# Tiles without rows put first in the table of a mixture-of-experts kernel, and its output additions set between GpSimd's weight splits

## The chip, the cores and the metric

The kernel runs on one core of one Trainium2 chip. The metric is device time in microseconds (us) of one execution; the median of three runs before the change is 369.8 us (368.83 to 370.32).

## The reference

The input is 16 images with 32 text tokens each. The images are cut into 36 patches each, normalized and projected to 256 features, and a class token and the text are joined: 16 sequences of 69 tokens, 1104 tokens in all. One attention layer with a rotation of queries and keys follows, and then the feed-forward layer, which is what the change touches:

```python
h = h + attention(layernorm(h))
x = layernorm(h)
shared_out = gelu(x @ shared_up) @ shared_down          # 256 -> 1024 -> 256
probs = softmax(x @ router_w)                           # 8 experts
top_k_prob, top_k_idx = top_k(probs, 2)
for e in range(8):                                      # each of the same size as the shared one
    routed_out += gate[e] * (gelu(x @ routed_up[e]) @ routed_down[e])
return shared_out + routed_out + x (without the norm)
```

Each token goes to 2 of the 8 routed experts. The inputs are fixed, and they send 261, 332, 223, 188, 292, 449, 216 and 247 tokens to experts 0 to 7.

## The kernel before

**Stages.** Patches and attention come first. The shared expert follows on TensorE, and beside it VectorE works out the routing. Then a loop of 25 steps (`step`, L988 on TensorE) handles the routed experts.

**Tiles.** The pairs of token and expert are packed into tiles of 128 rows, each of one expert. An expert fills whole tiles, so the table has room for the worst case of 25 tiles (TILES). With these inputs the experts take 3, 3, 2, 2, 3, 4, 2 and 2 tiles, 21 in all. Tiles 21 to 24 have no rows: their lanes point to 128 spare rows behind the tokens, and they are computed like all others, with the last expert's weights. `rtab[:, 1, :]` holds the tiles of each expert, `rtab[:, 2, :]` (L1308, a running sum) the tile at which each expert ends. From the ends come the slots of the tokens (L1309 to L1316), the expert of each tile (L1341 to L1350), and `tend_int` (L1318), which GpSimd reads.

**TensorE.** In step s it transposes the rows of tile s+2, multiplies tile s+1 by its expert's upper matrix (after `w_ready` says that both halves of that expert's weights are there), transposes the hidden values of tile s, and multiplies those of tile s-1 by the lower matrix, which counts `ffn_done` up. VectorE then scales the result by the gate and writes it to `xy_all` (L1406), which counts `y_ready` up. The engine takes its instructions in this order.

**GpSimd** has one list of work in a fixed order, too:

- It turns the weights of each expert x (x = 0 is the shared one, x = 1 to 8 are experts 0 to 7) into a high and a low part, in two halves. A split of a half is one TENSOR_SCALAR (L385) and one TENSOR_TENSOR (L386). After it the next load into the staging buffer is issued (L375), of 1 MB; the loads run out with the second half of x = 7. The parts go into a ring of four places, so expert x takes the place of x-4. Before the first half of x = 5 to 8, GpSimd waits until all tiles of x-4 are done, `pool.wait_ge(ffn_done, tiles_before(x - RING) + 1)`.
- It gathers the rows of each tile from DRAM with an indirect DMA (`gather_rows`, L492). Thirteen come early, and the rest stand in pairs between the splits.
- It adds the result of each tile to the output in DRAM with an indirect DMA that accumulates (`add_rows`, L502). Two tiles of different experts can hold the same token, so before the addition of tile t GpSimd waits for the completion of the additions of all tiles before its expert's first (`additions`, worked out at L1353 to L1358; at least one addition in any case). The four tiles without rows share the spare rows, so each of them waits for all that come before it.

In this kernel all 25 additions stand behind the last split:

```python
            pool.wait_ge(r_additions, 1)
            add_rows(0, TILES)
```

SyncE moves gathered rows to TensorE's buffer, and waits for the last addition at the end.

Of the kernel before, what the change touches and what calls it, by code (L numbers as in the profile page):

```python
# [9 lines left out]
ALU = mybir.AluOpType  # L10
# [3 lines left out]
P = 128  # L14

NB, NPATCH, NTXT, D, F, NE = 16, 36, 32, 256, 1024, 8
# [29 lines left out]
TILES = (2 * T - 1) // P + NE  # L46
CAP = -(-T // P)
RING = 4
# [3 lines left out]
NX = NE + 1  # L52
GROUPS_OF = [-(-min(SN * (q + 1), T) // GT) for q in range(NSG)]
FREE_ROWS = 13
# [8 lines left out]
def fusion_layer(nc, patches, txt, cls_token, cls_pos, ln1_gb, tok_w, tok_bias, ln2_g, ln2_b,  # L63
# [5 lines left out]
    def sb(name, shape, dt=F32, where=ctx, side="left"):  # L69
        return where.enter_context(nc.sbuf_tensor(name, shape, dt, side=side))  # L70

    def sem(name):
        return ctx.enter_context(nc.semaphore(name))
# [5 lines left out]
    with ctx:  # L79
# [6 lines left out]
        stage = sb("stage", [P, 2, UPW])  # L86
        rsm = sb("rsm", [P, 8, NT])
        rtab = sb("rtab", [P, 4, NE])
        etab = sb("etab", [P, TILES])
        ecmp = sb("ecmp", [P, TILES * NE])  # L90
        eplace = sb("eplace", [1, TILES], I32)
        ekeep = sb("ekeep", [1, 2, TILES])
        ytab = sb("ytab", [1, 2, TILES])
# [44 lines left out]
        n = KP * D  # L138
# [97 lines left out]
        r_additions = sem("r_additions")  # L236
# [125 lines left out]
        def _(pool):  # L362
# [7 lines left out]
            def load_weights(n):  # L370

                if n < 2 * NX:
                    if n >= 2:
                        pool.wait_ge(w_free, n - 1)
                    pool.dma_start(stage[:, n % 2, :], (w_up, w_dn)[n % 2][n // 2, :, :]).then_inc(w_in[n % 2], 16)  # L375

            def tiles_before(x):

                return pool.value_load(tend_int[0:1, x - 1:x], min_val=0, max_val=TILES)

            def split(x, part, c0, c1):

                pool.wait_ge(w_in[part], 16 * (x + 1))
                hi, lo = (ring[:, x % RING, v, UPW * part + c0:UPW * part + c1] for v in range(2))
                link(nc.gpsimd.tensor_scalar(hi, stage[:, part, c0:c1], 1.0, 0.0, ALU.mult, ALU.add))  # L385
                return nc.gpsimd.tensor_tensor(lo, stage[:, part, c0:c1], hi.bitcast(F32), ALU.subtract)  # L386

            def turn_done(x):

                pool.wait_ge(w_free, 2 * x + 2)  # L390
                pool.sem_inc(w_ready, 4)

            def prepare_half(x, part):

                if x > RING and part == 0:

                    pool.wait_ge(ffn_done, tiles_before(x - RING) + 1)
                    pool.sem_inc(slot_free, 1)
                elif x in (RING - 1, RING) and part == 0:

                    pool.wait_ge(ffn_done, 1)
                split(x, part, 0, UPW).then_inc(w_free, 1)
                if part == 1:
                    turn_done(x)
                load_weights(2 * x + part + 2)
# [82 lines left out]
            def gather_rows(t0, t1):  # L488
                for t in range(t0, t1):
                    if t >= 4:  # L490
                        pool.wait_ge(rows_in[t % 4], 16 * (t // 4))
                    pool.indirect_dma_start(  # L492
                        xy_all[:, t, :], None, xn_d,
                        bass.IndirectOffsetOnAxis(ap=dest[:, t:t + 1].bitcast(U32), axis=0)).then_inc(rows_in[t % 4], 16)

            def add_rows(t0, t1):
                for t in range(t0, t1):
                    if t >= 1:
                        pool.wait_ge(y_out, pool.value_load(additions[0:1, t:t + 1], min_val=16, max_val=16 * TILES))  # L499
                        pool.sem_inc(rows_free, 1)  # L500
                    pool.wait_ge(y_ready, t + 1)
                    pool.indirect_dma_start(out, bass.IndirectOffsetOnAxis(ap=dest[:, t:t + 1].bitcast(U32), axis=0),  # L502
                                            xy_all[:, t, :], None, compute_op=ALU.add).then_inc(y_out, 16)
# [11 lines left out]
            prepare_half(3, 0)  # L515
            prepare_half(3, 1)
            pool.wait_ge(base_out, 16 * (NSG + 1))
            gather_rows(FREE_ROWS, FREE_ROWS + 2)
            prepare_half(4, 0)
            gather_rows(FREE_ROWS + 2, FREE_ROWS + 4)  # L520
            prepare_half(4, 1)
            gather_rows(FREE_ROWS + 4, FREE_ROWS + 6)


            t = FREE_ROWS + 6
            for x in range(RING + 1, NX):
                for part in range(2):
                    prepare_half(x, part)
                    n = min(t + 2, TILES)
                    gather_rows(t, n)  # L530
                    t = n
            pool.wait_ge(r_additions, 1)
            add_rows(0, TILES)


        @block.scalar
# [505 lines left out]
        def _(dve):  # L1042
            v = nc.vector
            link_count = [0]

            def link(ins):

                link_count[0] += 1
                ins.then_inc(s_dve, 1)
                dve.wait_ge(s_dve, link_count[0])  # L1050
# [224 lines left out]
            for k in range(2):  # L1275
# [8 lines left out]
                if k == 0:  # L1284

                    link(v.scalar_tensor_tensor(out=rout[:, 3, :], in0=pick, scalar=-2.0, in1=pk,
                                                op0=ALU.mult, op1=ALU.add))
# [18 lines left out]
                                 small[:, S_THR:S_THR + CAP].unsqueeze(1).to_broadcast([P, NE, CAP]), ALU.is_gt))  # L1306
            link(v.tensor_reduce(rtab[:, 1, :], c3, AX.X, ALU.add))
            link(v.tensor_tensor_scan(rtab[:, 2, :], small[:, S_ONE:S_ONE + NE], rtab[:, 1, :], 0.0, ALU.mult, ALU.add))  # L1308
            link(v.tensor_tensor(rtab[:, 3, :], rtab[:, 2, :], rtab[:, 1, :], ALU.subtract))  # L1309
            link(v.tensor_scalar(rtab[:, 3, :], rtab[:, 3, :], float(P), None, ALU.mult))  # L1310
            link(v.tensor_tensor(n3(rout[:, 5, :]), n3(ps[:, 6, 0:NE * NT]),
# [2 lines left out]
            for k in range(2):  # L1314
# [10 lines left out]
                                        op0=ALU.mult, op1=ALU.add))  # L1325
# [26 lines left out]
            tile_no = small[0:1, S_TILE:S_TILE + TILES]  # L1352
            link(v.tensor_tensor(e3[0:1], e3[0:1], rtab[0:1, 2, :].unsqueeze(1).to_broadcast([1, TILES, NE]), ALU.mult))  # L1353
            link(v.tensor_reduce(ytab[:, 0, :], e3[0:1], AX.X, ALU.max))
            link(v.scalar_tensor_tensor(out=ytab[:, 1, :], in0=tile_no, scalar=rtab[0:1, 2, NE - 1:NE], in1=tile_no,
                                        op0=ALU.is_ge, op1=ALU.mult))
            link(v.tensor_tensor(ytab[:, 0, :], ytab[:, 0, :], ytab[:, 1, :], ALU.max))
            v.tensor_scalar(additions[:, :], ytab[:, 0, :], 1.0, 16.0, ALU.max, ALU.mult).then_inc(r_additions, 1)  # L1358

# [104 lines left out]
```

## Time and profile before

| | |
|---|---|
| median of 3 runs | 369.8 us (368.83 to 370.32) |
| the profiled execution, device time | 369.48 us |
| its span, first to last instruction | 367.5 us |
| TensorE busy | 312.1 us, 85% |
| GpSimd busy | 200.6 us, 55% |
| VectorE busy | 160.8 us, 44% |
| ScalarE busy | 155.1 us, 42% |
| mean granted TensorE clock | 0.945 |

PE is TensorE, DVE VectorE, ACT ScalarE, POOL GpSimd, SP SyncE; PEq and POOLq are the engines' sequencers. "L386" is line 386 of the kernel. Times in a timeline are counted from the start of the span. "Idle before <- X" says how long the engine had nothing to do ahead of an instruction and what ended that; "issue" means that no event in the profile explains it. All durations used below are from the one profiled execution, whose device time lies 0.3 us under the median of the runs.

### The profile page before, as it was taken

The page shows a single profiled execution, that of the slowest core. Times are in us where ns is not written, and L with a number is a line of the kernel's source. Part 1 is how long each engine was busy: PE and PEld are TensorE (multiplying, and loading weights), DVE is VectorE, ACT ScalarE, POOL GpSimd, SP SyncE. Part 2 cuts the span into 40 slices and gives each one's busy share as a digit, 9 for nine tenths or more (in the row PEclk, how much of TensorE's full clock was granted, in tenths as well). Part 3 has the DMA queues.
Part 4 walks back from the last instruction along what each step waited for, and adds up shares of the span by engine and source line. Part 5 has one row for each costly group of instructions (what it writes and reads, how often), then busy time and mean ns, then how long its engine had stood idle before and what let it go on. Part 6 is the DMA issues. An engine that isn't in the chain of part 4 may idle for free.

```text
span 367.5 us, 6713 instructions
## 1 busy us (share of the span) xinstructions
PE 312.1 (85%) x2083; PEld 278.1 (76%) x2084; DVE 160.8 (44%) x404; ACT 155.1 (42%) x334; POOL 200.6 (55%) x152
## 2 busy tenths in 40 slices
PE   0678877999659988999799999999999999999700
PEld 0445566888558887999698999999989999999600
DVE  3165758888562339764232332333333323323200
ACT  2365723566766644353243434334234343342100
POOL 1133214655846000266788988889998356563531
PEclk9999896999958899999999999999999999999965
DMA  7936010121452421057344444443440444443321
GB/s 231 200 110 213 20 45 2 40 83 55 155 195 78 141 83 46 16 159 295 102 141 161 159 159 170 157 171 115 142 143 14 57 72 57 60 54 43 37 28 23
DMA packets 20674, 38.87 MB, mean 106 GB/s; under 512 B 2680, under 2 KB 16975, under 8 KB 18351
## 3 DMA queue, kind: packets, MB, share of 16 engines
q0 software_dynamic: 7392, 25.43, 25.7%
q1 hardware_dynamic: 12974, 12.99, 11.8%
q10 hardware_dynamic: 288, 0.20, 0.2%
q8 instruction: 11, 0.18, 0.2%
q14 instruction: 9, 0.07, 0.1%
HBM read 27.80 MB, written 6.93 MB: 94 GB/s over the span
## 4 chain that ended last, share of the span: by engine, by line
PE 28%; POOL 27%; DMA 14%; DVE 11%; issue 11%; ACT 4%; POOLq 3%; SPq 0%; PEldq 0%; DVEq 0%; ACTq 0%
POOL ring L386 15%; DMA out_tokens<-xy_all,dest 12%; PE ps L913 7%; POOL ring L385 6%; PE ps L862 4%; PE ps L864 4%; PE ps L863 4%; PE ps L769 3%; POOL xy_all L492 3%; POOLq L499 2%; DMA xp<-in_patches 2%; ACT xT L557 2%; PE ps L833 1%; POOL stage L375 1%; DVE h L1152 1%
## 5 line engine op out<-in xcount | busy, mean ns | idle before, releaser
L386 POOL TENSOR_TENSOR ring<-stage,ring 128x512 fp32r<-128x512 f32 (+1 forms) x28 | 75.8, 2706 | 2.3
L1400 DVE TENSOR_TENSOR hgT<-ps,hgT 128x512 fp32r<-128x512 f32 x50 | 32.2, 687 | 71.7 <-ACT hgT L735 71.7
L502 POOL DMA_INDIRECT out_tokens<-xy_all,dest x25 | 39.1, 1564 | 40.4 <-DMA out_tokens<-xy_all,dest 30.0
L862 PE MATMUL ps<-ring,hgT 128*128 x200 | 58.6, 293 | 2.1 <-DVE xy_all L1406 1.5
L863 PE MATMUL ps<-ring,hgT 128*128 x200 | 56.7, 283 | 0.0
L864 PE MATMUL ps<-ring,hgT 128*128 x200 | 56.5, 283 | 0.0
L727 ACT ACTIVATE hg<-ps 128x512 f32<-128x512 f32 x50 | 29.9, 598 | 47.1 <-PE ps L864 47.1
L492 POOL DMA_INDIRECT xy_all<-normalized_tokens,dest x25 | 24.7, 989 | 43.7 <-DVE dest L1362 36.4
L862 PE MATMUL ps<-ring,xgT 128*128 x100 | 41.0, 410 | 1.2 <-issue 0.7
L862 PEld LDWEIGHTS ps<-ring,hgT 128*128 128x128 f32 x200 | 38.2, 191 | 2.5 <-issue 2.5
L864 PE MATMUL ps<-ring,xgT 128*128 x100 | 39.1, 391 | 0.0
L863 PE MATMUL ps<-ring,xgT 128*128 x100 | 39.1, 391 | 0.0
L863 PEld LDWEIGHTS ps<-ring,hgT 128*128 128x128 f32 x200 | 38.4, 192 | 0.1
L864 PEld LDWEIGHTS ps<-ring,hgT 128*128 128x128 f32 x200 | 38.3, 192 | 0.0
L385 POOL TENSOR_SCALAR ring<-stage 128x512 fp32r<-128x512 f32 (+1 forms) x28 | 32.8, 1173 | 3.1 <-PEq L992 2.5
L710 ACT ACTIVATE xgT<-ps 128x256 fp32r<-128x256 f32 x25 | 9.6, 386 | 55.0 <-PE ps L745 55.0
L913 PE MATMUL ps<-ring,hid 128*128 128x256 f32 x216 | 31.1, 292 | 0.2 <-DVE base L1224 0.2
L913 PEld LDWEIGHTS ps<-ring,hid 128*128 128x128 f32 x216 | 30.1, 200 | 0.5 <-issue 0.5
L1406 DVE TENSOR_SCALAR xy_all<-ps,gate 128x256 f32 (+1 forms) x25 | 12.1, 484 | 40.3 <-PE ps L864 40.3
L735 ACT ACTIVATE hgT<-ps 128x512 fp32r<-128x512 f32 x50 | 27.1, 599 | 2.7 <-PE ps L745 2.7
L745 PE MATMUL ps<-mats,hg 128*128 128x128 f32 x200 | 25.9, 272 | 0.0
L745 PEld LDWEIGHTS ps<-mats,hg 128*128 128x128 f32 x200 | 23.3, 140 | 3.1
(177 smaller groups left out, 606.9 us busy)
## 6 DMA issues: line engine op xcount, KB each, us to landing
stage<-in_w_up POOLq DMA_DIRECT2D x9, 1024.0 KB, 5.2
stage<-in_w_dn POOLq DMA_DIRECT2D x9, 1024.0 KB, 5.4
xg<-xy_all SPq DMA_DIRECT2D x25, 128.0 KB, 2.0
xp<-in_patches SPq DMA_DIRECT2D x5, 324.0 KB
normalized_tokens<-hn SPq DMA_DIRECT2D x4, 276.0 KB
residual_tokens<-h SPq DMA_DIRECT2D x4, 276.0 KB
ring<-in_tok_w SPq DMA_DIRECT2D x1, 768.0 KB, 6.8
base<-residual_tokens SPq DMA_DIRECT2D x2, 384.0 KB, 3.8
```

The lines of the kernel that those rows point to most:

```text
L385: link(nc.gpsimd.tensor_scalar(hi, stage[:, part, c0:c1], 1.0, 0.0, ALU.mult, ALU.add))
L386: return nc.gpsimd.tensor_tensor(lo, stage[:, part, c0:c1], hi.bitcast(F32), ALU.subtract)
L492: pool.indirect_dma_start(xy_all[:, t, :], None, xn_d, bass.IndirectOffsetOnAxis(ap=dest[:, t:t + 1].bitcast(U32), axis=0)).then_inc(rows_ ...
L502: pool.indirect_dma_start(out, bass.IndirectOffsetOnAxis(ap=dest[:, t:t + 1].bitcast(U32), axis=0), xy_all[:, t, :], None, compute_op=ALU. ...
L727: nc.scalar.activation(hg[:, 1 - c, 512 * half:512 * (half + 1)], ps[:, hidden_bank + half, :], ACT.Gelu).then_inc(e_act, 1)
L735: nc.scalar.activation(hgT[:, c, 0, 4 * half:4 * half + 4, :], ps[:, turned_bank + half, :].rearrange("p (k t) -> p k t", k=4), ACT.Copy). ...
L745: return nc.tensor.transpose(o, i, ident[0:n, 0:n])
L862: nc.tensor.matmul(o, a[0], b[0], start=n == 0, stop=False)
L863: nc.tensor.matmul(o, a[0], b[1], start=False, stop=False)
L864: last = nc.tensor.matmul(o, a[1], b[0], start=False, stop=n == len(pairs) - 1)
L913: last = nc.tensor.matmul(ps[:, down_bank[j], 0:D], a[x], b[y], start=f == 0 and m == 0, stop=f == KF - 1 and m == 2)
L1400: v.tensor_tensor(hgT[:, c, 1, 4 * half:4 * half + 4, :], ps[:, turned_bank + half, :].rearrange("p (k t) -> p k t", k=4), hgT[:, c, 0, 4 ...
```

## The change

Two things are changed. On VectorE, two instructions are added after the running sum: `unused` is 25 minus the number of tiles that have rows, and all ends are moved up by it. So the tiles without rows become tiles 0 to 3, which take the weights of expert 0, and each expert's tiles come four later. The additions' table is changed to match (tiles 0 to 3 wait for each other, expert 0's for these four, and each later expert's for all tiles before its first). On GpSimd, additions 0 to 11 are set between the splits, and 12 to 24 stay behind the last one. The wait on `r_additions` moves up.

```diff
@@ -86,6 +86,7 @@
         stage = sb("stage", [P, 2, UPW])
         rsm = sb("rsm", [P, 8, NT])
         rtab = sb("rtab", [P, 4, NE])
+        unused = sb("unused", [P, 1])
         etab = sb("etab", [P, TILES])
         ecmp = sb("ecmp", [P, TILES * NE])
         eplace = sb("eplace", [1, TILES], I32)
@@ -515,22 +516,34 @@
             prepare_half(3, 0)
             prepare_half(3, 1)
             pool.wait_ge(base_out, 16 * (NSG + 1))
-            gather_rows(FREE_ROWS, FREE_ROWS + 2)
+            pool.wait_ge(r_additions, 1)
+
+
+
+
+            gather_rows(13, 15)
             prepare_half(4, 0)
-            gather_rows(FREE_ROWS + 2, FREE_ROWS + 4)
+            gather_rows(15, 17)
             prepare_half(4, 1)
-            gather_rows(FREE_ROWS + 4, FREE_ROWS + 6)
-
-
-            t = FREE_ROWS + 6
-            for x in range(RING + 1, NX):
-                for part in range(2):
-                    prepare_half(x, part)
-                    n = min(t + 2, TILES)
-                    gather_rows(t, n)
-                    t = n
-            pool.wait_ge(r_additions, 1)
-            add_rows(0, TILES)
+            gather_rows(17, 19)
+            add_rows(0, 1)
+            prepare_half(5, 0)
+            gather_rows(19, 21)
+            add_rows(1, 2)
+            prepare_half(5, 1)
+            gather_rows(21, 23)
+            add_rows(2, 3)
+            prepare_half(6, 0)
+            gather_rows(23, 25)
+            prepare_half(6, 1)
+            add_rows(3, 5)
+            prepare_half(7, 0)
+            prepare_half(7, 1)
+            add_rows(5, 8)
+            prepare_half(8, 0)
+            add_rows(8, 12)
+            prepare_half(8, 1)
+            add_rows(12, TILES)
 
 
         @block.scalar
@@ -1306,6 +1319,8 @@
                                  small[:, S_THR:S_THR + CAP].unsqueeze(1).to_broadcast([P, NE, CAP]), ALU.is_gt))
             link(v.tensor_reduce(rtab[:, 1, :], c3, AX.X, ALU.add))
             link(v.tensor_tensor_scan(rtab[:, 2, :], small[:, S_ONE:S_ONE + NE], rtab[:, 1, :], 0.0, ALU.mult, ALU.add))
+            link(v.tensor_scalar(unused[:, :], rtab[:, 2, NE - 1:NE], -1.0, float(TILES), ALU.mult, ALU.add))
+            link(v.tensor_scalar(rtab[:, 2, :], rtab[:, 2, :], unused[:, :], None, ALU.add))
             link(v.tensor_tensor(rtab[:, 3, :], rtab[:, 2, :], rtab[:, 1, :], ALU.subtract))
             link(v.tensor_scalar(rtab[:, 3, :], rtab[:, 3, :], float(P), None, ALU.mult))
             link(v.tensor_tensor(n3(rout[:, 5, :]), n3(ps[:, 6, 0:NE * NT]),
@@ -1352,8 +1367,7 @@
             tile_no = small[0:1, S_TILE:S_TILE + TILES]
             link(v.tensor_tensor(e3[0:1], e3[0:1], rtab[0:1, 2, :].unsqueeze(1).to_broadcast([1, TILES, NE]), ALU.mult))
             link(v.tensor_reduce(ytab[:, 0, :], e3[0:1], AX.X, ALU.max))
-            link(v.scalar_tensor_tensor(out=ytab[:, 1, :], in0=tile_no, scalar=rtab[0:1, 2, NE - 1:NE], in1=tile_no,
-                                        op0=ALU.is_ge, op1=ALU.mult))
+            link(v.tensor_scalar(ytab[:, 1, :], tile_no, unused[0:1, :], None, ALU.min))
             link(v.tensor_tensor(ytab[:, 0, :], ytab[:, 0, :], ytab[:, 1, :], ALU.max))
             v.tensor_scalar(additions[:, :], ytab[:, 0, :], 1.0, 16.0, ALU.max, ALU.mult).then_inc(r_additions, 1)
 
```

## Rows read from the trace of the kernel before

**Rows 1.** Page, part 4: the chain that ended last, by engine and by line.

```profile
PE 28%; POOL 27%; DMA 14%; DVE 11%; issue 11%; ACT 4%; POOLq 3%; SPq 0%; PEldq 0%; DVEq 0%; ACTq 0%
POOL ring L386 15%; DMA out_tokens<-xy_all,dest 12%; PE ps L913 7%; POOL ring L385 6%; PE ps L862 4%; PE ps L864 4%; PE ps L863 4%; PE ps L769 3%; POOL xy_all L492 3%; POOLq L499 2%; DMA xp<-in_patches 2%; ACT xT L557 2%; PE ps L833 1%; POOL stage L375 1%; DVE h L1152 1%
```

**Rows 2.** Busy time of each engine (number of instructions) in two stretches; clock, DMA share.

```profile
176.39:282.20 105.81, 104.08 (x693) 94.46 (x694) 33.76 (x63) 40.53 (x79) 96.02 (x46) 1.00 0.41 140
282.20:349.50 67.30, 64.63 (x455) 59.62 (x453) 21.20 (x38) 22.77 (x44) 34.43 (x22) 1.00 0.40 53
```

**Rows 3.** Timeline of DVE, L1406: the results of tiles 2, 6, 20 and 24.

```profile
205.82 0.48 DVE L1406 TENSOR_SCALAR xy_all<-ps,gate 128x256 f32 x1 [1.51 <-PE ps L864]
...
232.62 0.48 DVE L1406 TENSOR_SCALAR xy_all<-ps,gate 128x256 f32 x1 [1.49 <-PE ps L864]
...
326.51 0.48 DVE L1406 TENSOR_SCALAR xy_all<-ps,gate 128x256 f32 x1 [1.49 <-PE ps L864]
...
348.97 0.48 DVE L1406 TENSOR_SCALAR xy_all<-ps,gate 128x256 f32<-128x256 f32 x1 [4.30 <-PE ps L864]
```

**Rows 4.** Timeline of POOL: splits, loads, gathers, and the first addition.

```profile
214.84 1.91 POOL L385 TENSOR_SCALAR ring<-stage 128x2048 fp32r<-128x2048 f32 x1
216.83 4.62 POOL L386 TENSOR_TENSOR ring<-stage,ring 128x2048 fp32r<-128x2048 f32 x1
...
242.30 0.60 POOL L375 DMA_DIRECT2D stage<-in_w_up  x1 [0.30 <-POOL ring L386]
243.20 1.01 POOL L492 DMA_INDIRECT xy_all<-normalized_tokens,dest  x1 [0.30 <-issue]
244.52 0.95 POOL L492 DMA_INDIRECT xy_all<-normalized_tokens,dest  x1 [0.30 <-issue]
...
252.71 0.60 POOL L375 DMA_DIRECT2D stage<-in_w_dn  x1 [0.60 <-POOL ring L386]
...
277.55 4.62 POOL L386 TENSOR_TENSOR ring<-stage,ring 128x2048 fp32r<-128x2048 f32 x1
283.11 1.68 POOL L502 DMA_INDIRECT out_tokens<-xy_all,dest  x1 [0.94 <-POOL ring L386]
```

**Rows 5.** Timeline of POOL: additions 1 and 2, and the last one.

```profile
287.70 1.57 POOL L502 DMA_INDIRECT out_tokens<-xy_all,dest  x1 [2.91 <-DMA out_tokens<-xy_all,dest]
289.57 1.57 POOL L502 DMA_INDIRECT out_tokens<-xy_all,dest  x1 [0.30 <-issue]
...
360.10 1.56 POOL L502 DMA_INDIRECT out_tokens<-xy_all,dest  x1 [2.92 <-DMA out_tokens<-xy_all,dest]
```

**Rows 6.** Waits of POOL from 150 us on: us in total, times, longest.

```profile
POOL out_tokens L502 <- DMA out_tokens<-xy_all,dest: 30.0, 11, 3.1
...
POOL out_tokens L502 <- DVE xy_all L1406: 6.1, 2, 3.1
...
POOL out_tokens L502 <- issue: 3.3, 11, 0.3
```

**Rows 7.** Line L502: issue to landing of the additions.

```profile
DMA to landing us min/median/max: 3.6/3.7/3.9
```

**Rows 8.** Timeline of DVE: two small linked instructions of the routing.

```profile
139.48 0.17 DVE L1309 TENSOR_TENSOR rtab<-rtab 128x8 f32<-128x8 f32 x1
139.69 0.17 DVE L1310 TENSOR_SCALAR rtab<-rtab 128x8 f32<-128x8 f32 x1
```

**Rows 9.** Timeline of PE: a wait of the shared expert for DVE.

```profile
143.99 0.41 PE L862 MATMUL ps<-hT_n,ring 128*128 128x384 f32 x1 [0.78 <-DVE hid L1216]
```

**Rows 10.** Line L375, window 201 to 202 us: one load, issue to landing.

```profile
L375 POOL DMA_DIRECT2D stage<-in_w_up x1: 601/601/601, 201.2 to 201.2; - x1
...
DMA to landing us min/median/max: 5.1/5.1/5.1
```

**Rows 11.** Line L492, window 201.5 to 205 us: two gathers behind that load.

```profile
L492 POOL DMA_INDIRECT xy_all<-normalized_tokens,dest x2: 947/986/1024, 202.1 to 203.5; - x2
...
DMA to landing us min/median/max: 3.5/4.0/4.5
```

## The prediction

> **What bounds the kernel now.** I began with the chain of work that ended last [rows 1]: GpSimd's splits (L386 and L385) and the additions to the output together hold a third of the span. This is one chain of GpSimd in the last 190 us, first the splits, then the additions. Next I compared the engines by stretch [rows 2]. TensorE is busy for 104 of 106 us while the splits run and for 65 of 67 us after them, at full clock (2.4 GHz): the two engines run side by side, and the question is which ends last. TensorE takes 6.705 us per tile, (326.51 - 205.82) / 18, and its last result is out at 348.97 + 0.48 = 349.45 us [rows 3]. GpSimd ends its splits at 277.55 + 4.62 = 282.17 us [rows 4] and issues its last addition at 360.10 us [rows 5]. The span ends 7.4 us after that issue (367.5 - 360.1). So GpSimd sets the end, some 11 us behind TensorE.
>
> What makes its additions long is the waits among them. An addition that waits for nothing starts 0.30 + 1.56 = 1.86 us after the one before. One that must see an earlier addition land starts 4.59 us after it, as addition 1 does [rows 5]. There are 12 such waits (at tiles 1, 3, 6, 8, 10, 13, 17, 19 and 21 to 24, by the sizes of the experts). The waits' view has them as 11 for the DMA and 2 under VectorE's name, of which one is an ordinary 0.3 us: (30.0 - 0.3 + 6.1) / 12 = 2.98 us of idle each, 2.68 more than without a wait [rows 6]. Landing itself takes 3.7 us [rows 7]. Check: 12 x 1.86 + 12 x 4.54 = 76.8, and the rows have 360.10 - 283.11 = 77.0.
>
> **The change, step by step.** (1) Two linked VectorE instructions are added in the routing. One such step takes 139.69 - 139.48 = 0.21 us [rows 8], and TensorE waits for this chain [rows 9], so everything behind it comes 0.4 us later. Bounds: 0 if hidden elsewhere, 0.5. The instruction exchanged in the additions' table is one for one and costs nothing; behind it come only the copies for GpSimd's gathers, which run far ahead of their use, and uncovered it would be a fraction of the 0.21.
>
> (2) The tiles move. TensorE computes 25 tiles as before, so its own time stays. But expert 0 now ends with tile 6 instead of tile 2. The first half of x = 5 waits for that. Before, tile 2 was done at 205.82, ahead of the split's start at 214.84, so the wait cost nothing [rows 3, 4]. Now the split starts at 232.62 + 0.4 + 0.2 for the start (an estimate, between 0 and the 0.3 us of idle that GpSimd shows between its own DMAs) = **233.2 us, 18.4 us later**. Of that time only addition 0 uses 1.9 us; gathers 19 to 24 and all else stand behind the split in GpSimd's order. The gathers aren't missed: tile 19 is first read some 50 us later. The later gates (tiles 9, 11, 13) have passed when GpSimd reaches them.
>
> (3) From 233.2 us to addition 12: eight splits of 216.83 + 4.62 - 214.84 = 6.61 us make 52.9. Three loads after a first half cost 0.30 + 0.60 each, three after a second half 0.60 + 0.60: 6.3. Six gathers at 1.3 make 7.8 [rows 4]. (These terms give 214.84 + 67.0 = 281.8 for the kernel before; it shows 282.17.) Additions 1 to 11 at 1.86 make 20.5. The addition behind the last split starts 0.6 later than the usual 0.3 [rows 4]. Three waits remain here: 7 (for 6) and 10 (for 9) at 2.7 each, and 4 (for 3). The others land behind a split.
>
> Addition 3 is issued 0.9 us after a load of 1 MB. The nearest row is a gather 0.9 us behind a load: the load landed at 201.2 + 5.1 = 206.3, the gather at 202.1 + 4.5 = 206.6 [rows 10, 11]. I take the same for the addition: 4 starts 3.9 us later than unwaited. Bounds: 2.7 if the load doesn't hold it; and, if an addition's whole transfer (3.7 - 1.6 = 2.1 us) comes after the load, 1.7 more here and 1.3 at addition 7. The Trainium skill, DMA: Bandwidth & Descriptors, section SWDGE vs HWDGE vs iDMA, says that only one queue is allocated for GpSimd's DMAs; by that rule addition 3 couldn't pass the load, and without it the sum would be 1.2 us lower. The trace's gathers agree with the rule.
>
> Sum: 52.9 + 6.3 + 7.8 + 20.5 + 0.6 + (2.7 + 2.7 + 3.9) = 97.4, and 0.3 for addition 12's own start: **330.9 us**.
>
> (4) From 12 to 24: twelve starts, of which those at the experts' bounds wait (14, 17, 21, 23): 8 x 1.86 + 4 x 4.54 = 33.0. The last addition is issued at **363.9 us against 360.1: 3.8 us later**. The tail of 7.4 us behind it stays. So the new order removes five of twelve waits (13.4 us) and hides addition 0 (1.9 us), but pays 18.4 us at the gate and 1.2 more at addition 4; this leaves 4.3, which agrees with the sum to the half microsecond that its terms are good for.
>
> (5) The last weights are late for TensorE. The second half of x = 8 comes behind additions 8 to 11 and is ready at about 330.2. TensorE wants it for tile 23, when tile 20 is done, at 326.5 + 0.4 = 326.9 [rows 3]. It waits 3.3 us, and its last result comes at 349.45 + 0.4 + 3.3 = 353.2. The price on the path is nothing, because addition 24 isn't reached until 363.9; without that cover of 10.7 us it would be 3.3. The weights of x = 5, 6 and 7 are ready 14, 12 and 16 us early.
>
> The profiled execution was 369.5, so the same one would take 373.3. Against the median of 369.8 I say **373.6 us**.
>
> **The rivals.** A difference of 0.5%, 1.85 us, is about what a measurement of this kernel can tell from no change.
>
> *TensorE becomes the bound (faster).* If the landing waits vanished because their DMAs landed beside splits and other additions, GpSimd would be 3.9 + 6 x 2.7 = 20.1 us earlier and reach addition 24 at 343.8. Then tile 24's result decides: 349.45 + 0.4 + 0.4 = 350.2 for the last issue, 9.9 us earlier: 359.9 us. The case decides once 14 of the 20 us go. For it speaks that the last twelve tiles are the only ones left in one piece; against it that the same pairs at the experts' bounds wait 2.98 us each in the kernel before, and nothing is put between these pairs after tile 12. Chance 0.10.
>
> *The soft terms fall short (same).* The load doesn't hold addition 3 (-1.2), the two instructions are hidden (-0.4), landing takes 3.6 instead of 3.7 (-0.1 at eight places): +1.4 instead of +3.8, 371.2 us. Chance 0.13.
>
> *Weight loads hold the additions longer (slower still).* With the upper bounds of step 3, +3.0, and landing at 3.9 us, +0.9 over the seven waits: 377.5 us. For it speaks that an addition reads and writes the output where a gather only reads. Chance 0.16.
>
> *The tiles don't move (same).* If the ends stayed, the gate at tile 2 would have passed, x = 5 would start at 217.1, and the same terms with two waits instead of three would bring the last weights at about 311. TensorE would want them for tile 19, when tile 16 is done, at 299.7 + 0.4, and lose 11 us; its last result would come at 361 and the last addition at about 361.6: 371.3 us. Against it speaks that both `tend_int` and the slots are worked out behind the shift. Chance 0.03.
>
> **How the numbers follow.** The forecast has 0.58 and the longer hold 0.16, so slower has 0.74; the two cases near no change have 0.16; TensorE as the bound, and so faster, 0.10. The predicted time is that of the forecast. The range goes from 370.8, under the soft case (with the gate's 0.2 and the last split's release also at nothing), to 377.8, over the longer hold; it leaves out the faster case and some of the edges.
>
> **What would show it.** Right: GpSimd idle for some 16 us before the first half of x = 5, ended by tile 6 at about 233 us; TensorE idle for some 3 us ahead of tile 23's upper products, for the weights; addition 12 near 331 and the last near 364; seven additions from 1 to 24 with an idle of 3 to 5 us. Wrong: no such gap at x = 5 (the gate isn't what I think), additions at the experts' bounds that start after 1.9 us, or a last addition that waits for tile 24's result instead of for a DMA.

## The result and the profile after

The changed kernel takes 377.4 us (median of 10 runs, 375.5 to 378.4) against 371.2 us for the kernel before in the same comparison: a ratio of 1.0155, with a 95% interval of 1.0116 to 1.0194. It is slower, by 6.2 us between the medians.

The profiled executions of the changed kernel (381.8 us) and of run e7 below (368.5 us) are slower ones, 4.4 and 3.8 us above the medians that their ratios go with. Times are therefore compared below from the result of tile 0 on; from there the granted clock is 1.00 in all executions as long as TensorE doesn't stop. That counts from 192.24 us in the kernel before and from 198.57 us here, and the stretch from there to the last addition holds all that the change moves, but for the two VectorE instructions. Tile 0's result in the kernel before (timeline of VectorE, as [rows 3]):

```profile
192.24 0.48 DVE L1406 TENSOR_SCALAR xy_all<-ps,gate 128x256 f32<-128x256 f32 x1 [1.34 <-PE ps L864]
```

| kernel | tile 0's result to tile 24's | tile 0's result to the issue of the last addition |
|---|---|---|
| before | 156.7 us | 167.9 us |
| changed | 163.8 us | 173.8 us |

The last addition comes 5.97 us later. The answer to [rows 1], the chain that ended last (page, part 4), shows where it now runs:

```profile
PE 41%; POOL 19%; DVE 11%; issue 11%; DMA 8%; ACT 5%; POOLq 3%; SPq 0%; DVEq 0%
POOL ring L387 9%; PE ps L875 8%; PE ps L876 8%; PE ps L877 7%; PE ps L926 6%; DMA out_tokens<-xy_all,dest 6%; POOL ring L386 4%; PE ps L782 4%; PE ps L758 4%; POOL out_tokens L503 3%; POOLq L500 2%; ACT xT L570 1%; PE ps L846 1%; DVE h L1165 1%; PE ps L991 1%
```

TensorE's share of the chain rises from 28% to 41% and GpSimd's falls from 27% to 19%. The chain now goes through TensorE's tiles as far as tile 6 and only then through GpSimd. The timeline of VectorE at the tiles' results (as [rows 3]; tiles 0, 6, 20, 21 and 24):

```profile
198.57 0.48 DVE L1420 TENSOR_SCALAR xy_all<-ps,gate 128x256 f32<-128x256 f32 x1 [1.28 <-PE ps L877]
...
238.78 0.48 DVE L1420 TENSOR_SCALAR xy_all<-ps,gate 128x256 f32 x1 [1.43 <-PE ps L877]
...
332.25 0.48 DVE L1420 TENSOR_SCALAR xy_all<-ps,gate 128x256 f32 x1 [1.43 <-PE ps L877]
...
346.90 0.48 DVE L1420 TENSOR_SCALAR xy_all<-ps,gate 128x256 f32 x1 [1.41 <-PE ps L877]
...
362.35 0.48 DVE L1420 TENSOR_SCALAR xy_all<-ps,gate 128x256 f32<-128x256 f32 x1 [4.10 <-PE ps L877]
```

The timeline of GpSimd (as [rows 4, 5]), from addition 0 to the last one:

```profile
221.71 1.64 POOL L503 DMA_INDIRECT out_tokens<-xy_all,dest  x1 [0.30 <-issue]
238.81 1.92 POOL L386 TENSOR_SCALAR ring<-stage 128x2048 fp32r<-128x2048 f32 x1 [15.46 <-PE ps L877]
...
280.57 0.60 POOL L376 DMA_DIRECT2D stage<-in_w_dn  x1 [0.59 <-POOL ring L387]
281.95 1.64 POOL L503 DMA_INDIRECT out_tokens<-xy_all,dest  x1 [0.78 <-issue]
287.73 1.60 POOL L503 DMA_INDIRECT out_tokens<-xy_all,dest  x1 [4.14 <-DMA out_tokens<-xy_all,dest]
...
304.12 0.58 POOL L376 DMA_DIRECT2D stage<-in_w_dn  x1 [0.61 <-POOL ring L387]
305.48 1.67 POOL L503 DMA_INDIRECT out_tokens<-xy_all,dest  x1 [0.78 <-issue]
307.45 1.57 POOL L503 DMA_INDIRECT out_tokens<-xy_all,dest  x1 [0.30 <-issue]
313.11 1.54 POOL L503 DMA_INDIRECT out_tokens<-xy_all,dest  x1 [4.09 <-DVE xy_all L1420]
...
333.40 4.49 POOL L387 TENSOR_TENSOR ring<-stage,ring 128x2048 fp32r<-128x2048 f32 x1
339.36 1.58 POOL L503 DMA_INDIRECT out_tokens<-xy_all,dest  x1 [1.47 <-issue]
...
372.40 1.55 POOL L503 DMA_INDIRECT out_tokens<-xy_all,dest  x1 [0.30 <-issue]
```

Read it from the top. Addition 0 is followed by 15.46 us of nothing, which tile 6 ends at 238.78: the first half of x = 5 starts 0.03 us later. Between 281.95 and 287.73 addition 4 waits for addition 3, which stands behind the load issued at 280.57; addition 7 waits for 6 in the same way. The last split ends at 333.40 + 4.49 = 337.89, addition 12 follows at 339.36 and addition 24 at 372.40, 33.04 us later. Tile 24's result had been there for 9.6 us. The waits of GpSimd and of TensorE in the same execution (us in total, times, longest):

```profile
POOL out_tokens L503 <- DMA out_tokens<-xy_all,dest: 16.4, 6, 4.1
POOL ring L386 <- PE ps L877: 15.5, 1, 15.5
POOL out_tokens L503 <- DVE xy_all L1420: 7.3, 3, 4.1
```

```profile
PE ps L875 <- POOLq L392: 6.0, 1, 6.0
```

Against [rows 6], the additions' waits under the DMA's and VectorE's names fall from 36.1 to 23.7 us, and one wait of 15.5 us for TensorE is new. TensorE itself stops once, for 6.0 us, ahead of tile 23's upper products: the weights of x = 8.

### The profile page after: what moved, and what is told of

Its sections match the earlier page's. It is cut to its first block, busy times and chain, and to the rows that moved or that the text cites. A ratio compares the mean times of both kernels' runs of the same rounds, so it can differ in the third digit from the quotient of the medians.

```text
span 379.8 us, 6714 instructions
## 1 busy us (share of the span) xinstructions
PE 315.7 (83%) x2083; PEld 278.8 (73%) x2084; DVE 161.0 (42%) x406; ACT 155.0 (41%) x334; POOL 201.0 (53%) x152
## 4 chain that ended last, share of the span: by engine, by line
PE 41%; POOL 19%; DVE 11%; issue 11%; DMA 8%; ACT 5%; POOLq 3%; SPq 0%; DVEq 0%
POOL ring L387 9%; PE ps L875 8%; PE ps L876 8%; PE ps L877 7%; PE ps L926 6%; DMA out_tokens<-xy_all,dest 6%; POOL ring L386 4%; PE ps L782 4%; PE ps L758 4%; POOL out_tokens L503 3%; POOLq L500 2%; ACT xT L570 1%; PE ps L846 1%; DVE h L1165 1%; PE ps L991 1%
## 5 line engine op out<-in xcount | busy, mean ns | idle before, releaser
L875 PE MATMUL ps<-ring,hgT 128*128 x200 | 58.0, 290 | 2.1 <-DVE xy_all L1420 1.5
L876 PE MATMUL ps<-ring,hgT 128*128 x200 | 55.9, 279 | 0.0
L877 PE MATMUL ps<-ring,hgT 128*128 x200 | 55.9, 279 | 0.0
L875 PE MATMUL ps<-ring,xgT 128*128 x100 | 42.1, 421 | 7.0 <-POOLq L392 6.0
L386 POOL TENSOR_SCALAR ring<-stage 128x512 fp32r<-128x512 f32 (+1 forms) x28 | 35.8, 1279 | 16.6 <-PE ps L877 15.5
L876 PE MATMUL ps<-ring,xgT 128*128 x100 | 40.1, 401 | 0.0
L877 PE MATMUL ps<-ring,xgT 128*128 x100 | 39.8, 398 | 0.0
L875 PEld LDWEIGHTS ps<-ring,hgT 128*128 128x128 f32 x200 | 37.6, 188 | 2.6 <-issue 2.6
L876 PEld LDWEIGHTS ps<-ring,hgT 128*128 128x128 f32 x200 | 37.7, 188 | 0.0
L877 PEld LDWEIGHTS ps<-ring,hgT 128*128 128x128 f32 x200 | 37.6, 188 | 0.0
L723 ACT ACTIVATE xgT<-ps 128x256 fp32r<-128x256 f32 x25 | 9.6, 386 | 53.7 <-PE ps L758 53.7
L926 PEld LDWEIGHTS ps<-ring,hid 128*128 128x128 f32 x216 | 29.2, 195 | 0.5 <-issue 0.5
L782 PE MATMUL ps<-ring,xT 128*108 128x256 f32 (+1 forms) x72 | 24.5, 509 | 3.9 <-ACT xT L570 3.9
L875 PEld LDWEIGHTS ps<-ring,xgT 128*128 128x128 f32 x100 | 19.3, 193 | 11.1 <-issue 7.7
```

Source lines behind the costliest of these rows:

```text
L782: nc.tensor.matmul(o, xT[:, i % 2, c, 0:r], tw[:, c, :], start=c == 0, stop=False)
L875: nc.tensor.matmul(o, a[0], b[0], start=n == 0, stop=False)
L876: nc.tensor.matmul(o, a[0], b[1], start=False, stop=False)
L877: last = nc.tensor.matmul(o, a[1], b[0], start=False, stop=n == len(pairs) - 1)
L926: last = nc.tensor.matmul(ps[:, down_bank[j], 0:D], a[x], b[y], start=f == 0 and m == 0, stop=f == KF - 1 and m == 2)
```

## The experiments

Each was compared with the kernel before on the same chip. The column on the right counts from tile 0's result to the issue of the last addition, in the profiled execution.

| kernel | ratio to before, 95% interval | to the last addition, us |
|---|---|---|
| changed | 1.0155 (1.0116 to 1.0194) | 173.8 |
| e1, order only | 1.0341 (1.0248 to 1.0434) | 182.7 |
| e2, spread only | 1.0123 (1.0072 to 1.0174) | 172.5 |
| e3, loads later | 1.0065 (1.0016 to 1.0115) | 172.0 |
| e4, last split first | 1.0197 (1.0105 to 1.0288) | 175.8 |
| e5, gathers in the gap | 0.9994 (0.9970 to 1.0018) | 166.5 |
| e6, gap filled | 0.9735 (0.9697 to 0.9773) | 156.6 |
| e7, old order, single additions | 0.9847 (0.9799 to 0.9895) | 163.4 |
| before | 1 | 167.9 |

**e1: the new order alone.**

```diff
 against the changed kernel
-            add_rows(0, 1)
             prepare_half(5, 0)
...
-            add_rows(8, 12)
             prepare_half(8, 1)
-            add_rows(12, TILES)
+            add_rows(0, TILES)
```

> The tiles without rows come first, as in the changed kernel, but all 25 additions stand behind the last split, as in the kernel before. Theory (GpSimd's chain sets the end, and the new order costs 18.4 us at the wait ahead of x = 5): GpSimd idles some 16 us there, the chain behind it is the old one, with 11 waits for a landing instead of 12 (18.4 - 2.7 = 15.7 us later than before): about 387 us, a ratio of 1.042 to the kernel before. Rival (the order is harmless, and it is the additions between the splits that cost): within 0.5% of the kernel before.

Measured: 386.2 us, and the last addition 14.9 us later than in the kernel before, where 15.7 were expected. The timeline of GpSimd in e1, at the start of x = 5 and at the first and last additions:

```profile
232.51 1.93 POOL L386 TENSOR_SCALAR ring<-stage 128x2048 fp32r<-128x2048 f32 x1 [17.35 <-PE ps L871]
...
300.64 1.67 POOL L503 DMA_INDIRECT out_tokens<-xy_all,dest  x1 [0.88 <-POOL ring L387]
...
374.99 1.56 POOL L503 DMA_INDIRECT out_tokens<-xy_all,dest  x1 [0.30 <-issue]
```

The idle time of 17.35 us stands ahead of x = 5, ended by tile 6, with no addition anywhere near it. So the new order costs by itself, at this one wait, and the spread gives back 182.7 - 173.8 = 8.9 us of it.

**e2: the spread alone.**

```diff
 against the changed kernel
-            link(v.tensor_scalar(unused[:, :], rtab[:, 2, NE - 1:NE], -1.0, float(TILES), ALU.mult, ALU.add))
-            link(v.tensor_scalar(rtab[:, 2, :], rtab[:, 2, :], unused[:, :], None, ALU.add))
...
-            link(v.tensor_scalar(ytab[:, 1, :], tile_no, unused[0:1, :], None, ALU.min))
+            link(v.scalar_tensor_tensor(out=ytab[:, 1, :], in0=tile_no, scalar=rtab[0:1, 2, NE - 1:NE], in1=tile_no,
+                                        op0=ALU.is_ge, op1=ALU.mult))
```

> The tiles stay in the old order, without rows last, and the additions are spread as in the changed kernel. Theory: the wait ahead of x = 5 has passed when GpSimd comes to it, so there is no gap there; but the eleven additions ahead of the last split bring the weights of x = 8 at about 314 us, where TensorE wants them at 300 for tile 19. TensorE stands still for some 14 us, runs slower for a while after that, and its last result, near 365 us, and not GpSimd sets the end: 6 us later than before, about 377 us, a ratio of 1.016. Rival (the spread is a gain that the order alone eats up): 10 us faster than before, a ratio of 0.973, with the additions ending on TensorE's last tile near 350 us.

Measured: 376.3 us. TensorE's waits, and the timeline of GpSimd at the start of x = 5 and at the end:

```profile
PE ps L875 <- POOLq L392: 13.7, 1, 13.7
```

```profile
218.29 2.51 POOL L386 TENSOR_SCALAR ring<-stage 128x2048 fp32r<-128x2048 f32 x1
...
366.56 1.55 POOL L503 DMA_INDIRECT out_tokens<-xy_all,dest  x1 [3.03 <-DVE xy_all L1419]
```

The gap at x = 5 is gone, as it should be. TensorE stops for 13.7 us for the last weights, and the last addition starts 0.3 us after tile 24's result is written (365.77 + 0.48): here TensorE sets the end, late. Both halves of the change lose alone, the order through GpSimd's wait and the spread through late weights. In the changed kernel the last split ends 19.0 us later than here, counted from tile 0's result (139.3 us instead of 120.3), mostly through the wait at x = 5, but the order makes the weights due four tiles of 6.68 us later. The difference of 7.7 us is what shortens the stop from 13.7 to 6.0 us.

**e3: two loads behind the additions.**

```diff
-            def prepare_half(x, part):
+            def prepare_half(x, part, load=True):
...
-            prepare_half(6, 1)
+            prepare_half(6, 1, load=False)
             add_rows(3, 5)
+            load_weights(15)
...
-            prepare_half(7, 1)
+            prepare_half(7, 1, load=False)
             add_rows(5, 8)
+            load_weights(17)
```

> The changed kernel, with two loads of 1 MB (the ones ahead of additions 3 to 4 and 5 to 7) issued after those additions instead of ahead of them. Theory (an addition behind a load lands only after it): additions 3 and 6 land 3.7 us after their issue, so additions 4 and 7 start 4.5 us after the ones before them and not 5.8 and 5.7; with 0.5 us of idle less ahead of 3 and 5 the end comes 2 to 3 us earlier than in the changed kernel, 0.6% of it. Rival (additions between splits are slower as such): the two distances stay at 5.7 and nothing is gained.

Measured: 375.9 us, and the last addition 1.8 us earlier than in the changed kernel, a little less than the 2 to 3 us expected. The timeline of GpSimd at additions 3 and 4 and at 6 and 7:

```profile
277.74 1.63 POOL L504 DMA_INDIRECT out_tokens<-xy_all,dest  x1 [1.52 <-issue]
282.38 1.58 POOL L504 DMA_INDIRECT out_tokens<-xy_all,dest  x1 [3.01 <-DVE xy_all L1423]
...
302.29 1.56 POOL L504 DMA_INDIRECT out_tokens<-xy_all,dest  x1 [0.30 <-DVE xy_all L1423]
306.88 1.56 POOL L504 DMA_INDIRECT out_tokens<-xy_all,dest  x1 [3.04 <-DMA out_tokens<-xy_all,dest]
```

The distances are 4.64 and 4.59 us instead of 5.78 and 5.66, those of an ordinary wait for a landing. So in the changed kernel's execution the load ahead of them held additions 3 and 6, by 1.1 us each. The intervals of the two kernels' ratios lie next to each other; the distances in the trace carry this reading, not the times.

**e4: the last split ahead of additions 8 to 11.**

```diff
             prepare_half(8, 0)
-            add_rows(8, 12)
             prepare_half(8, 1)
-            add_rows(12, TILES)
+            add_rows(8, TILES)
```

> The changed kernel, with additions 8 to 11 moved behind the last split. Theory (TensorE's stop of 6 us at tile 23 lies beside GpSimd's longer chain and costs nothing): the weights of x = 8 come 9 us earlier, the stop is gone, and the end is no earlier, because GpSimd has the same work and one more wait for a landing (at addition 12): 2 to 3 us later than the changed kernel, a ratio of about 1.022 to the kernel before. Rival (the late weights of x = 8 are what makes the change slower): the stop's 6 us and the slow matmuls behind it come back, 6 to 8 us earlier than the changed kernel, at or below the kernel before.

Measured: 380.7 us. TensorE no longer stops for weights, and tile 24's result comes 156.0 us after tile 0's (194.84) instead of 163.8. The last addition is nevertheless 2.0 us later than in the changed kernel. The timelines of VectorE at tile 24's result and of GpSimd at the last addition:

```profile
350.83 0.48 DVE L1419 TENSOR_SCALAR xy_all<-ps,gate 128x256 f32<-128x256 f32 x1 [4.26 <-PE ps L876]
```

```profile
370.67 1.55 POOL L503 DMA_INDIRECT out_tokens<-xy_all,dest  x1 [0.30 <-issue]
```

So TensorE's stop, with what follows it, lies wholly beside GpSimd's chain and costs nothing in the changed kernel.

**e5: the last six gathers in the gap.**

```diff
             add_rows(0, 1)
+            gather_rows(19, 25)
             prepare_half(5, 0)
-            gather_rows(19, 21)
             add_rows(1, 2)
             prepare_half(5, 1)
-            gather_rows(21, 23)
             add_rows(2, 3)
             prepare_half(6, 0)
-            gather_rows(23, 25)
```

> The changed kernel, with the six gathers of tiles 19 to 24 issued behind addition 0, in the time in which GpSimd idles ahead of x = 5, and nothing else moved. Theory (every instruction behind that wait adds to GpSimd's chain, and every one ahead of it is free): the idle time shrinks from 15.5 to about 8 us, the start of x = 5 stays, and the last addition is issued 7.7 us earlier, 166 us behind tile 0's result against 173.8 in the changed kernel and 167.9 in the one before; the weights of x = 8 are ready 2 us before TensorE wants them, so its stop is gone. About 0.5% faster than the kernel before. Rival (the chain behind the wait is paced by landings of DMAs and not by GpSimd's instructions): the gathers' time turns into longer waits, and the time is that of the changed kernel.

Measured: 370.8 us, no difference from the kernel before, where 0.5% was expected. TensorE doesn't stop. The timeline of GpSimd at the start of x = 5 and at the end:

```profile
236.03 1.91 POOL L386 TENSOR_SCALAR ring<-stage 128x2048 fp32r<-128x2048 f32 x1 [7.94 <-PE ps L875]
...
362.27 1.56 POOL L503 DMA_INDIRECT out_tokens<-xy_all,dest  x1 [0.30 <-issue]
```

The idle time is 7.94 us, and the last addition comes 173.8 - 166.5 = 7.4 us earlier, close to the 7.7 us of the six gathers. The gathers gave 6.8 us of it: additions 1 and 2, now straight behind a load, start 0.79 us after it, where they started 0.30 us after a gather. The other 0.6 us are the distances of additions 4 and 7, 5.42 us each in this execution. Against the kernel before this leaves 1.4 us of gain less the two VectorE instructions, 0.3% of the time, which the interval doesn't separate from nothing. So what was moved ahead of the wait became free, and behind it 6.8 of its 7.7 us had been paid.

**e6: the gap filled, and single additions behind the splits.**

```diff
             add_rows(0, 1)
+            gather_rows(19, 21)
+            add_rows(1, 2)
+            gather_rows(21, 23)
+            add_rows(2, 3)
+            gather_rows(23, 25)
+            add_rows(3, 4)
             prepare_half(5, 0)
-            gather_rows(19, 21)
-            add_rows(1, 2)
+            add_rows(4, 5)
             prepare_half(5, 1)
-            gather_rows(21, 23)
-            add_rows(2, 3)
+            add_rows(5, 6)
...
             prepare_half(8, 0)
-            add_rows(8, 12)
+            add_rows(10, 11)
             prepare_half(8, 1)
-            add_rows(12, TILES)
+            add_rows(11, TILES)
```

> The tiles without rows first; the idle time ahead of x = 5 takes the six gathers and additions 1 to 3 beside addition 0, in turns, so that each addition lands beside the next gathers; behind it stands one addition after each split. Theory: no wait for a landing is left ahead of the last split but one (in the gap), which ends near 308 us; the last group of additions runs from there, waits for TensorE's results in the end, and the last is issued within 1 us of tile 24's result, 157.5 us behind tile 0's: 10 us faster than the kernel before, a ratio of 0.973. Rival (the new order costs as such): no faster than the kernel before.

Measured: 360.9 us, 2.65% faster than the kernel before, and by the two ratios 4% faster than the changed one. The timeline of GpSimd at addition 3, the start of x = 5, additions 11 and 12, and the last two:

```profile
233.46 1.61 POOL L503 DMA_INDIRECT out_tokens<-xy_all,dest  x1 [0.72 <-issue]
236.28 1.91 POOL L386 TENSOR_SCALAR ring<-stage 128x2048 fp32r<-128x2048 f32 x1 [1.22 <-PE ps L882]
...
313.53 1.57 POOL L503 DMA_INDIRECT out_tokens<-xy_all,dest  x1 [1.48 <-issue]
318.08 1.55 POOL L503 DMA_INDIRECT out_tokens<-xy_all,dest  x1 [2.98 <-DMA out_tokens<-xy_all,dest]
...
350.17 1.55 POOL L503 DMA_INDIRECT out_tokens<-xy_all,dest  x1 [4.01 <-DMA out_tokens<-xy_all,dest]
352.63 1.55 POOL L503 DMA_INDIRECT out_tokens<-xy_all,dest  x1 [0.92 <-DVE xy_all L1425]
```

The idle time ahead of x = 5 is down to 1.22 us. The last split's additions start at 313.53, and the last one starts 0.28 us after tile 24's result is written (351.87 + 0.48): TensorE, which never stops here, is the bound. So the new order is not a cost as such. This version beats both kernels.

**e7: the old order with single additions.**

```diff
 against the changed kernel: the VectorE lines as in e2, and
-            add_rows(0, 1)
             prepare_half(5, 0)
             gather_rows(19, 21)
-            add_rows(1, 2)
+            add_rows(0, 1)
             prepare_half(5, 1)
             gather_rows(21, 23)
-            add_rows(2, 3)
+            add_rows(1, 2)
...
             prepare_half(8, 0)
-            add_rows(8, 12)
+            add_rows(6, 7)
             prepare_half(8, 1)
-            add_rows(12, TILES)
+            add_rows(7, TILES)
```

> The old order of the tiles, without rows last, and no added VectorE instruction; one addition behind each split from x = 5 on, 0 to 6, and 7 to 24 behind the last. Theory (the spread is enough where the weights stay in time): the weights of x = 6 and x = 8 are ready 1 to 3 us before TensorE wants them, seven waits for a landing ahead of the last split are gone, the rest of the additions catch up with TensorE by tile 21, and the last is issued within 1 us of tile 24's result: 157.5 us behind tile 0's, 10 us faster than the kernel before, a ratio of 0.973, the same as with the tiles without rows first. Rival (only the new order takes the four waits of the tiles without rows off the end): the last four additions still end some 11 us behind TensorE, and the gain is under 3 us.

Measured: a ratio of 0.9847, and the last addition 163.4 us behind tile 0's result, 4.5 us earlier than in the kernel before where 10 were expected: about half of the gain. TensorE doesn't stop. The timeline of GpSimd at additions 7 and 8 and at the last four:

```profile
301.98 1.57 POOL L503 DMA_INDIRECT out_tokens<-xy_all,dest  x1 [1.48 <-issue]
306.79 1.55 POOL L503 DMA_INDIRECT out_tokens<-xy_all,dest  x1 [3.24 <-DMA out_tokens<-xy_all,dest]
...
344.61 1.55 POOL L503 DMA_INDIRECT out_tokens<-xy_all,dest  x1 [3.04 <-DMA out_tokens<-xy_all,dest]
350.14 1.55 POOL L503 DMA_INDIRECT out_tokens<-xy_all,dest  x1 [3.97 <-DMA out_tokens<-xy_all,dest]
354.64 1.55 POOL L503 DMA_INDIRECT out_tokens<-xy_all,dest  x1 [2.95 <-DMA out_tokens<-xy_all,dest]
359.09 1.55 POOL L503 DMA_INDIRECT out_tokens<-xy_all,dest  x1 [2.90 <-DMA out_tokens<-xy_all,dest]
```

My working for this run was wrong: from addition 7 on, nine waits are left, not a few, and these 17 starts take 57.1 us. Addition 21 comes at 344.6 where TensorE had its tile at 336.6, and the other three tiles without rows then follow 4.5 to 5.5 us apart (4.5 to 4.6 in the kernel before). The rival was partly right. Seven of these additions fit ahead of the last weights, eleven do so with the new order, whose gap also takes the serial additions of the tiles without rows. The two kernels differ in more than the order, so the 6.8 us between e6 and e7 are the price of all of this together.

**e8 and e9: the place of the new tile.** e8 is the kernel before with one line more, e9 the kernel before itself.

```diff
         rtab = sb("rtab", [P, 4, NE])
+        unused = sb("unused", [P, 1])
```

> The kernel before, with the one-column tile of the changed kernel allocated and not used, so that the tiles behind it lie elsewhere. In all kernels that have this tile, TensorE needed 155.8 to 156.0 us from the first to the last tile's result where it did not stop, and 156.7 in the kernel before. If the places in memory make that difference: about 155.9 here, with the additions still ending the kernel, so no other time. If the order or the additions make it: 156.7.

> The kernel before once more, unchanged, on the chip of the run above: 156.7 us from the first to the last tile's result if that time belongs to the kernel, 155.9 if it belongs to the chip or to the run.

Measured in one run each: 156.1 us from tile 0's result to tile 24's in e8 and 156.6 in e9. The groups of the lower products (busy us, mean ns of one), e8 first:

```profile
L864 PE MATMUL ps<-ring,hgT 128*128 x200 | 56.0, 280 | 0.0
```

```profile
L863 PE MATMUL ps<-ring,hgT 128*128 x200 | 56.6, 283 | 0.0
```

The 600 lower products take 3 ns less each with the tiles behind `unused` moved. The other kernels with `unused` in which TensorE doesn't stop (e1, e4, e5, e6 and e7) take 155.8 to 156.0 us, with 279 or 280 ns for this group, against 156.6 and 156.7 us and 283 ns in the two executions of the kernel before. So about half a microsecond of what TensorE's loop is shorter by in them goes with the place in memory, not with the order. The whole times of these two runs (376.8 and 369.7 us) differ ahead of tile 0 and tell nothing of this.

## Why the prediction was right, point by point

The direction, the place and the mechanism were as predicted, and the time lies in the range, 3.8 us above the value given.

- **Step 1** (0.4 us for the two instructions). From the copy of the counts (`rtab`) to the addition of the slots takes 1.99 us instead of 1.53, and from that copy to tile 0's result 54.1 us (54.06 to 54.25 in six kernels) instead of 53.7 to 53.9 in four without the two instructions (before, e2, e7 and e9; e8, where the granted clock was 0.50 for a part of this stretch, took 56.9). Right.
- **Step 2** (x = 5 waits for tile 6). Right, with 0.03 us for the start where I took 0.2. Counted from tile 0, the split starts 17.6 us later than before, where I had given 18.0, and 1.9 us of that serve addition 0. e1 shows the wait alone.
- **Step 3** (97.7 us from there to addition 12). This is the term that was mis-sized: it took 339.36 - 238.81 = 100.55 us, 2.85 more, and three things make 2.65 of that. Addition 7 waited 1.1 us longer behind its load, near the upper bound of 1.3 (e3 takes it away). The additions behind a second half's load start 0.78 us after it, not 0.30: twice 0.5. Addition 12 starts 1.47 us after the last split instead of 0.90, where the row that I used was of addition 0. An addition straight behind a second half's split starts 1.47 to 1.52 us after it in all seven kernels with additions between the splits, and addition 0, which doesn't read a count from the table first, 0.88 to 0.95 us in the four kernels where it stands there. That the reading takes the time is my reading of the code and was not tried alone. It can't be the reading as such: addition 8 reads a count too, and starts 0.16 us after a first half's split, for whose end GpSimd doesn't wait.

  Addition 4 has the price that I gave, 5.78 against 5.76, but by luck. It started 0.5 us later behind its load than I took, and that load landed after 5.7 us and not after 5.1. The rows that I used give a landing after 4.5 us, 0.8 more than the usual 3.7; the 1.2 us that I took come from no row shown. In e4 and e5, which have the same loads ahead, the distances of additions 4 and 7 are 5.30 to 5.42 us, so a load's hold is 0.7 to 1.1 us in these executions. The Trainium skill (DMA: Bandwidth & Descriptors, section SWDGE vs HWDGE vs iDMA) states that GpSimd's DMAs have one queue; the 1.1 us that e3 takes from each of two additions agree with that rule.
- **Step 4** (33.0 us from addition 12 to 24). 33.04. The additions with a long idle from 1 on are 4, 7, 10, 14, 17, 21 and 23, as listed.
- **Step 5** (TensorE's stop costs nothing). Right as to its price (e4). The stop was 6.0 us, not 3.3: counted from tile 0's result, the weights came 2.1 us later than given, by the error of step 3, and TensorE wanted them 0.5 us earlier. The slower products behind the stop (last section) were not in the step at all.
- **The sum.** Counted from tile 0, I had given 3.8 - 0.4 = 3.4 us. Step 3 adds 2.85 and the gate takes 0.4 off (17.6 instead of 18.0), which makes 5.9 of the 5.97 measured. With the two instructions it is 6.3 us, and the medians differ by 6.2. So the change cost 2.4 us more than the 3.8 given. The other 1.4 us between the forecast and the time are the kernel before, which took 371.2 us in this comparison and not the 369.8 that the forecast started from.
- **The rivals.** TensorE as the bound did not come, but e6 shows what it needs: work moved from behind the wait to ahead of it, and no pairs that wait for each other. It gives 9.9 us there by the forecast of that case, and 10.9 between the medians. The longer hold by the loads was partly true, and is the part of step 3 that e3 measures. That its time of 377.5 us is nearest to the measured one is chance: of its 3.0 us for the loads 1.1 came, and of its 0.9 for the landings nothing (an idle of 2.93 to 3.07 us at the five waits that no load holds, where 2.98 was taken). Some 1.5 us came from the late starts, for which the range had no bound, so that the time still lies inside it is partly luck. The order that doesn't take effect is ruled out by the gap itself. That rival's own price can be read from e2: 11 us of stop and a loss of 1.5 us were given, and they were 13.7 and 1.2%, some 4.6 us.

## What to carry to other kernels

A reordering of data moves every wait that is counted in that order. Here four tiles more ahead of the first expert turned a wait that had passed in the kernel before into 15 us of idle on the engine that ends last. Before such a change, list the waits of that engine with the time at which each passes now and then, and move whatever does not depend on it ahead of the one that becomes late. Six gathers moved alone won back 1.6% (e5); with additions in the gap too, and single ones behind the splits, the same idea became 4% faster (e6). And two operations that must see each other land should not stand next to each other, nor behind a big load of the same queue.

## What the runs showed of the hardware

After TensorE's stop of 6.0 us in the changed kernel its products came back at half speed. The windows' view there (busy time of PE, PEld, DVE, ACT and POOL, granted clock, DMA share, GB/s) and the timeline of TensorE:

```profile
325.00:332.00 7.00, 7.00 (x51) 6.45 (x50) 2.20 (x4) 2.56 (x5) 3.73 (x3) 1.00 0.35 38
...
340.00:342.00 2.00, 2.00 (x6) 1.52 (x6) 0.00 (x0) 0.60 (x1) 1.70 (x2) 0.50 0.27 20
...
344.00:347.00 3.00, 3.00 (x26) 2.93 (x25) 1.39 (x3) 0.65 (x2) 1.26 (x1) 1.00 0.16 25
```

```profile
338.24 0.79 PE L875 MATMUL ps<-ring,xgT 128*128 x1 [5.95 <-POOLq L392]
338.83 0.63 PE L876 MATMUL ps<-ring,xgT 128*128 x1
...
342.42 0.39 PE L876 MATMUL ps<-ring,xgT 128*128 x1
```

The granted clock is 1.00 ahead of the stop, 0.50 (1.2 of 2.4 GHz) up to 342 us, and 1.00 again; a product that takes 0.39 us takes 0.63. Tile 21's result is 14.65 us behind tile 20's: 6.68 for a tile, 5.95 for the stop, and 2.0 for the clock. In e3, behind a stop of 4.1 us, the clock cost 13.86 - 6.68 - 4.1 = 3.1 us, and in e2, behind one of 13.7 us, 22.54 - 6.68 - 13.7 = 2.2 us. So the price doesn't follow the length of the stop. In these three stops it follows the time that the clock stays at 0.50 after the products have come back: about 3.8 us here, 6.1 in e3 and 4.3 in e2, of which half is lost. I had not put this into step 5; on a path where TensorE sets the end it would have to be added to each such stop.
